# One block for both layers: semaphores cleared by GpSimd inside the first mixture, a join of five engines ahead of the last attention

## The chip, the core and the metric

The kernel runs on one core of one Trainium2 chip. The core has five engines with queues of their own: TensorE (PE, with its weight loads PEld), VectorE (DVE), ScalarE (ACT), GpSimd (POOL) and SyncE (SP). They wait for each other by semaphores only. The metric is the device time of one execution in microseconds, the median of the runs shown; lower is better.

## What is computed

An audio tower of two layers over 2048 tokens of width 256, in float32. Cut to what matters:

```python
h = tok(x)                                        # 16 segments of 128 tokens: softmax(x x^T / 16) x
h = h + attn0(layernorm(h))                       # 16 heads of 16, causal
h = h + moe0(layernorm(h))                        # 32 experts, top 4, at most 256 tokens each, plus a shared expert
h = h + attn1(layernorm(h))                       # one head of 256, causal
h = h + layernorm(h) + moe1(layernorm(h))         # 8 experts, top 2, at most 641 tokens each
return h
```

(In the last line the mixture adds its own input, the normalised h.) The mixtures pick experts by the token, so rows of tokens are scattered to places that are known only at run time.

## The kernel before

There are six phases, each written as one function that adds instructions for every engine: `setup`, `token_attention`, `head_attention` and `first_mixture` make the first layer, `last_attention` and `second_mixture` the second. Tokens go in 16 tiles of 128. Each engine's instructions are in the order in which the code is written, and an engine goes on to its next phase without waiting for the others, unless a semaphore says so.

Three things hold engines together. `done(eng, sem)` (L118 is its line) lets an engine drain, that is finish what it has started, and then increments a semaphore. `join(eng, sem, n)` does the same and then waits until n engines have. `settle` increments a semaphore without a drain (L113). Before `first_mixture` TensorE, ScalarE and VectorE join on `ha_done`. Semaphores are made by name, by `S("name")`, and each name takes a number of the hardware's.

Between the layers there is more. The first layer stands in one `nc.Block()`, the second in another. At the end of a block all five engines drain and meet in a barrier (L1765 in the profile, and L1772 at the end of the second). Then `S.clear()` runs: GpSimd drains and clears the numbers of all semaphores made so far (L50), and all engines meet in a second barrier (L51). Names made after that end in `_2`, and take the freed numbers from the lowest on.

In `first_mixture`, GpSimd first waits for the list of experts (`m0_listed`, from VectorE), loads the number of turns (L906), and stores zeros in the spare rows of `shares` with eight DMAs, two for each of the four slots v (L913, semaphores `m0_stored0` to `m0_stored3`). VectorE's `mine_of` (m_mine, L1086) and ScalarE's m_yw (L1022) wait for them before a slot is first used. Beside it TensorE, ScalarE and VectorE work on the shared expert. Then a loop goes over the active experts, four a turn, and for each GpSimd scatters two tiles of weighted rows to `shares` (L920). After the loop GpSimd waits until all of them have landed (L924).

In `last_attention` SyncE loads, tile by tile, four shares of each token from `shares` to la_ac (L1161); VectorE adds them to the residual (L1397 to L1405) and normalises; then come GpSimd's power for the norm, and TensorE.

Of the kernel before, what the change touches and what calls it, by code (L numbers as in the profile page):

```python
# [8 lines left out]
F32 = mybir.dt.float32  # L9
# [27 lines left out]
class Sems:  # L37
# [7 lines left out]
            self.made[name] = self.nc.alloc_semaphore(name + self.half)  # L45
        return self.made[name]

    def clear(self):

        self.nc.clear_and_free_semaphores(list(self.made.values()))  # L50
        self.nc.all_engine_barrier()  # L51
        self.made, self.half = {}, "_2"


class Tile:
# [763 lines left out]
def first_mixture(k):  # L819
# [2 lines left out]


    nc, S = k.nc, k.S
    TURN, SC = 4, CAP0 // P
    SG = 512 // P
    with nullcontext(k.tiles) as ctx:
# [29 lines left out]
        @block.sync  # L857
        def _(sp):

            for par in range(2):  # L860
                sp.wait_ge(S(f"r0_scattered{par}"), 16 * K0 * TILES // 2)
            sp.wait_ge(S("m0_listed"), 2)
            count = sp.value_load(turns[0:1, 0:1], min_val=1, max_val=E0 // TURN)

            def expert(at):
                return sp.value_load(order[0:1, at], min_val=0, max_val=top_e)

            def rows(e, v):
                sp.dma_start(x[:, v], rows_of[e]).then_inc(S(f"m0_x{v}"), 16)

            def weights(e, u):
                sp.dma_start(raw[:, u], k.io["moe0"][e]).then_inc(S(f"m0_raw{u}"), 16)

            for v in range(TURN):
                e = expert(slice(v, v + 1))
                rows(e, v)
                if v < 2:
                    weights(e, v)
            for v in range(2):
                sp.wait_ge(S("m0_cast"), v + 1)  # L880
                weights(expert(slice(v + 2, v + 3)), v)
            with sp.Fori(0, count) as i:
                for pair in range(TURN // 2):
                    both = [(i * TURN + v, v % 2, v) for v in (2 * pair, 2 * pair + 1)]
                    for m, u, v in both:

                        sp.wait_ge(S("m0_x_turned"), m + 1)
                        sp.wait_ge(S("m0_mine"), m + 1)
                        settle(sp, S("settled_sp"))
                        rows(expert(bass.ds(m + TURN, 1)), v)  # L890
                    for m, u, v in both:

                        sp.wait_ge(S("m0_cast"), m + 3)
                        settle(sp, S("settled_sp"))
                        weights(expert(bass.ds(m + TURN, 1)), u)
            for u in range(2):
                sp.wait_ge(S(f"m0_raw{u}"), (count * 2 + 2) * 16)
                settle(sp, S("settled_sp"))
            for v in range(TURN):
                sp.wait_ge(S(f"m0_x{v}"), (count + 1) * 16)  # L900
                settle(sp, S("settled_sp"))

        @block.gpsimd
        def _(pool):
            pool.wait_ge(S("m0_listed"), 2)
            count = pool.value_load(turns[0:1, 0:1], min_val=1, max_val=E0 // TURN)  # L906


            part = PAD0 // (TURN * SC)
            for v in range(TURN):  # L910
                for c in range(SC):
                    at = TOKENS * K0 + (v * SC + c) * part
                    pool.dma_start(k.shares[at:at + part, :], k.zeros[0:part, 0:D]).then_inc(S(f"m0_stored{v}"), 16)  # L913
            with pool.Fori(0, count) as i:
                for v in range(TURN):
                    m = i * TURN + v
                    pool.wait_ge(S("m0_y_weighted"), m * SC + SC)
                    settle(pool, S("settled_pool"))
                    for c in range(SC):
                        pool.indirect_dma_start(out=k.shares, out_offset=bass.IndirectOffsetOnAxis(ap=target[:, v, c:c + 1], axis=0),  # L920
                                                in_=yw[:, v, c, :], in_offset=None, bounds_check=TOKENS * K0 - 1,
                                                oob_is_err=False).then_inc(S(f"m0_stored{v}"), 16)
            for v in range(TURN):
                pool.wait_ge(S(f"m0_stored{v}"), (count + 1) * (16 * SC))  # L924

        @block.tensor
        def _(pe):
# [100 lines left out]
        def _(dve):  # L1028
# [67 lines left out]
            with dve.Fori(0, count) as i:  # L1096
                for pair in range(TURN // 2):
# [13 lines left out]
                    for m, u, v in both:  # L1111
                        lower(m + 2, u)
                        mine_of(m + 2, (v + 2) % TURN, i + (v + 2) // TURN)


def last_attention(k):

# [6 lines left out]
    with nullcontext(k.tiles) as ctx:  # L1124
# [30 lines left out]

        @block.sync
        def _(sp):
            def body(at):
                if a := at(0):
                    a.before(sp, S("la_added"), 2)  # L1160
                    sp.dma_start(ac[:, a.par], shares_of[bass.ts(a.t, P), :]).then_inc(S(f"la_ac{a.par}"), 16)  # L1161
                    if a.loop is None and a.const in (4, 5):

                        n = a.const - 3
                        sp.dma_start(k.raw[n - 1][:], k.io[f"w{n}"][0]).then_inc(S(f"m1_raw{n}"), 16)
                if r := at(5):
                    r.made(sp, S("la_z3"))
                    sp.dma_start(k.z1[bass.ts(r.t, P), :], z3[:, r.par]).then_inc(S(f"la_stored{r.par}"), 16)

                    r.made(sp, S("la_base"))  # L1170
                    sp.dma_start(k.out[bass.ts(r.t, P), :], base[:, r.par]).then_inc(S(f"la_out{r.par}"), 16)
            steps(sp, body, TILES, DEPTH, FIRST, TURN)
            for par in range(2):
                sp.wait_ge(S(f"la_stored{par}"), 16 * TILES // 2)
                sp.wait_ge(S(f"la_out{par}"), 16 * TILES // 2)

        @block.tensor
        def _(pe):
            def body(at):
                f, s, p, r = (at(n) for n in range(1, 5))  # L1180
                rr, ww = pair(r), pair(at(6))
# [60 lines left out]

        @block.scalar
        def _(act):
            act.preload_act_table(ACT.Exp)

            def body(at):
# [31 lines left out]

        @block.vector  # L1280
        def _(dve):
            dve.memset(k.count1[:], 0.0).then_inc(S("la_set"), 1)
            dve.wait_ge(S("la_set"), 1)

# [168 lines left out]

        @block.gpsimd
        def _(pool):
            def body(at):
                a, p, r, ww, w2 = at(0), at(3), at(4), pair(at(6)), pair(at(7))
                if r:
                    r.made(pool, S("la_z3"))
                    if r.const >= 2:  # L1460
                        pool.wait_ge(S(f"la_out{r.par}"), r.lap() * 16)
                    pool.tensor_tensor(base[:, r.par], k.h[:, r.t, :], z3[:, r.par], ALU.add).then_inc(S("la_base"), 1)
                for t, tag, made in ((a, "added", "a"), (p, "h", "h")):
                    if t:
                        t.made(pool, S(f"la_{tag}_ve"))
                        settle(pool, S("settled_pool"))
                        pool.tensor_tensor(k.rstd[:, bass.ds(t.t, 1)], k.mv[:, t.t, 1:2], k.nhalf[:], ALU.pow
                                           ).then_inc(S(f"la_{made}_rstd"), 1)

                for pr, t in ((ww, 0), (w2, 1)):  # L1470
                    if pr:
                        pr.made(pool, S("r1_to"))
                        pr.made(pool, S("r1_pay"), 2)
                        settle(pool, S("settled_pool"))
                        for n in range(K1):
                            pool.indirect_dma_start(out=k.table1, out_offset=bass.IndirectOffsetOnAxis(ap=to[:, pr.par, t, n:n + 1], axis=0),  # L1476
                                                    in_=pay[:, pr.par, t, n, :], in_offset=None, bounds_check=E1 * STRIDE1 - 1,
                                                    oob_is_err=False).then_inc(S(f"r1_scattered{pr.par}"), 16)
            steps(pool, body, TILES, DEPTH + 1, FIRST, TURN)
            for par in range(2):  # L1480
                pool.wait_ge(S(f"r1_scattered{par}"), 8 * K1 * TILES)
# [275 lines left out]
def build(nc, io, out, phases=None):  # L1757


    with ExitStack() as ctx:  # L1760
        k = Kernel(nc, ctx, io, out)
        allocate(k)
        with k.first_ctx:
            k.tiles = k.first_ctx
            with nc.Block() as k.block:  # L1765
                for phase in FIRST_LAYER:
                    phase(k)
            k.S.clear()
        with ExitStack() as k.tiles:

            k.raw = [k.sb(f"raw{n}", [P, FC1 * D], F32, k.tiles) for n in (1, 2)]
            with nc.Block() as k.block:  # L1772
                for phase in SECOND_LAYER:
                    phase(k)

# [44 lines left out]
```

## Time and profile before

| | us |
|---|---|
| median of 3 runs | 765.47 |
| the runs | 762.79, 765.51, 765.47 |
| the profiled execution | 763.75 |
| its span, first to last instruction | 761.7 |
| mean granted clock of TensorE | 0.917 of full speed |
| TensorE busy | 621.5 (82%) |
| VectorE busy | 487.6 (64%) |
| ScalarE busy | 354.7 (47%) |
| GpSimd busy | 329.9 (43%) |

The first mixture's work ends at about 354 us of the span, the last attention's first load is issued at 366.46. Waits, branches and drains belong to an engine's queue (written POOLq, SPq and so on) and are not counted as busy. A row gives what an instruction wrote and read as out<-in, the idle time of its engine before it in brackets, and what ended that idle time. A releaser is inferred: where the engine named had long been done, it was another.

### The profile page before, as it was taken

To read this page: it belongs to the slowest core of one execution; us is meant where nothing else is said; L and a number is where in the kernel's file an instruction comes from. 1 tells how busy PE (TensorE), PEld (TensorE's weight loads), DVE (VectorE), ACT (ScalarE), POOL (GpSimd) and SP (SyncE) were. 2 spreads that over 40 slices of the span, in tenths; PEclk is the share of its full clock that TensorE was granted. 3 is DMA by queue.
4 is the path that set the end of the run, shared out by engine and by line. 5 is a ranking of instruction groups with operands and counts; after the bars stand their busy time and mean duration, and the time that the engine had idled before them with its cause. 6 is when DMAs were issued, how large, how long until landed. Compare 5 with 4: busy or idle time off the path is not lost.

```text
span 761.7 us, 15594 instructions
## 1 busy us (share of the span) xinstructions
PE 621.5 (82%) x4737; PEld 559.3 (73%) x4737; DVE 487.6 (64%) x1616; ACT 354.7 (47%) x867; POOL 329.9 (43%) x351
## 2 busy tenths in 40 slices
PE   2869999999998476662399995089999999999994
PEld 2648988888887455552288773079999999999993
DVE  0854678777787686774389997145648557475461
ACT  1427777676665112542144442153726538356260
POOL 1220053535344441554025777532545555465513
PEclk9979999999997587998599997579999999999998
DMA  5499810000000033663374741214264352552412
GB/s 169 149 351 368 313 53 34 31 9 11 6 11 11 8 98 89 180 200 112 110 248 125 142 98 56 77 50 132 50 146 151 45 155 60 130 158 42 97 10 33
DMA packets 58336, 82.24 MB, mean 108 GB/s; under 512 B 14918, under 2 KB 46882, under 8 KB 56240
## 3 DMA queue, kind: packets, MB, share of 16 engines
q1 hardware_dynamic: 43056, 62.57, 26.7%
q0 software_dynamic: 14080, 17.15, 10.9%
q10 hardware_dynamic: 1152, 1.94, 0.9%
q8 instruction: 23, 0.38, 0.2%
q14 instruction: 25, 0.20, 0.1%
HBM read 46.13 MB, written 42.32 MB: 116 GB/s over the span
## 4 chain that ended last, share of the span: by engine, by line
PE 37%; DVE 6%; issue 4%; POOL 2%; DMA 2%; ACT 0%; SPq 0%; POOLq 0%; DVEq 0%
PE psum L1594 15%; PE psum L1618 15%; PE psum L1218 2%; PE psum L1633 2%; POOL table L1476 1%; PE psum L1231 1%; DMA m_slots<-table 1%; DVE la_statsa L1289 1%; DVE la_ac L1401 1%; DVE la_ac L1397 1%; DVE residual L1415 1%; DMA table<-la_pay,la_to 1%; DMA la_ac<-shares 1%; PE psum L1611 0%; PE psum L1211 0%
## 5 line engine op out<-in xcount | busy, mean ns | idle before, releaser
L1572 POOL DMA_INDIRECT out<-m_yw,m_slots x48 | 73.6, 1533 | 94.9 <-DVE m_yw L1728 82.9
L797 POOL DMA_INDIRECT rows<-ha_row,ha_to x64 | 64.7, 1011 | 95.3 <-DVE ha_row L689 74.8
L1618 PE MATMUL psum<-m_w2h,m_hh 128*128 128x256 f32 x320 | 92.4, 289 | 0.0
L1618 PE MATMUL psum<-m_w2h,m_hl 128*128 128x256 f32 x320 | 90.2, 282 | 0.0
L1618 PE MATMUL psum<-m_w2l,m_hh 128*128 128x256 f32 x320 | 90.1, 282 | 0.0
L1736 DVE TENSOR_TENSOR m_hl<-m_hf,m_hh 128x644 fp32r<-128x644 f32 x64 | 53.1, 829 | 40.2 <-ACT m_hh L1682 38.3
L1561 POOL DMA_INDIRECT m_x<-z,m_slots x48 | 57.2, 1191 | 45.2 <-DMA m_slots<-table 33.0
L1676 ACT ACTIVATE m_hf<-psum 128x644 f32<-128x644 f32 x64 | 45.1, 704 | 65.0 <-PE psum L1594 65.0
L547 ACT ACTIVATE ha_probs<-psum,ha_shift 128x128 f32<-128x128 f32 x256 | 73.2, 382 | 0.0
L459 PEld LDWEIGHTS psum<-ha_v,ha_pT 128*128 128x128 f32 x512 | 66.6, 203 | 2.6 <-issue 2.0
L459 PE MATMUL psum<-ha_v,ha_pT 128*128 128x17 f32 x512 | 66.6, 263 | 0.1
L614 DVE TENSOR_REDUCE ha_shift<-psum 128x4 f32<-128x512 f32 x64 | 42.8, 674 | 36.1 <-PE psum L437 35.9
L1618 PEld LDWEIGHTS psum<-m_w2h,m_hh 128*128 128x128 f32 x320 | 60.6, 189 | 1.5 <-DVE m_hl L1736 1.4
L1618 PEld LDWEIGHTS psum<-m_w2l,m_hh 128*128 128x128 f32 x320 | 60.3, 189 | 0.0
L1618 PEld LDWEIGHTS psum<-m_w2h,m_hl 128*128 128x128 f32 x320 | 60.2, 188 | 0.0
L1728 DVE TENSOR_SCALAR m_yw<-psum,m_slots 128x256 f32<-128x256 f32 (+1 forms) x48 | 23.0, 480 | 53.0 <-PE psum L1618 52.7
L540 ACT COPY ha_pT<-psum 128x512 f32<-128x512 f32 x64 | 38.1, 595 | 28.3 <-PE psum L449 27.4
L1594 PE MATMUL psum<-m_xh,m_w1h 128*128 128x322 f32 x256 | 50.1, 318 | 1.0 <-DVE m_xl L1749 1.0
L920 POOL DMA_INDIRECT shares<-m_yw,m_target x32 | 31.6, 988 | 43.3 <-ACT m_yw L1022 36.0
L1594 PE MATMUL psum<-m_xl,m_w1h 128*128 128x322 f32 x256 | 48.9, 314 | 0.0
L1594 PE MATMUL psum<-m_xh,m_w1l 128*128 128x322 f32 x256 | 48.8, 313 | 0.0
L1682 ACT CAST m_hh<-m_hf 128x644 fp32r<-128x644 f32 x64 | 46.8, 732 | 2.4
(267 smaller groups left out, 1565.8 us busy)
## 6 DMA issues: line engine op xcount, KB each, us to landing
raw<-in_w SPq DMA_DIRECT2D x16, 1024.0 KB, 5.0
rows<-zeros SPq DMA_DIRECT2D x4, 2176.0 KB, 16.7
shares<-zeros SPq DMA_DIRECT2D x4, 2048.0 KB, 17.1
la_ac<-shares SPq DMA_DIRECT2D x16, 512.0 KB, 4.7
m_x<-rows SPq DMA_DIRECT2D x20, 272.0 KB, 3.1
m_raw<-in_moe SPq DMA_DIRECT2D x20, 192.0 KB, 2.4
ta_xin<-in_x SPq DMA_DIRECT2D x16, 128.0 KB, 2.2
residual<-in_x SPq DMA_DIRECT2D x16, 128.0 KB, 2.2
```

Source lines behind the costliest of these rows:

```text
L459: mm = pe.matmul(bank[B_O][:, head * (HEAD + 1):(head + 1) * (HEAD + 1)], pT[:, g, n * P:(n + 1) * P], v[:, t.par, head], start=True, stop ...
L540: act.copy(pT[:, g], bank[B_PT][:]).then_inc(S("ha_pT"), 1)
L547: e_ = act.activation(probs[:, t.par, c * P:(c + 1) * P], bank[B_S + g][:, n * P:(n + 1) * P], ACT.Exp, bias=shift[:, t.par, c:c + 1])
L614: dve.tensor_reduce(shift[:, t.par, c], bank[B_S + g][:].rearrange("p (n q) -> p n q", n=4), AX.X, ALU.max, negate=True).then_inc(S("ha_sh ...
L797: pool.indirect_dma_start(out=k.rows0, out_offset=bass.IndirectOffsetOnAxis(ap=to[:, c_.par, n:n + 1], axis=0), in_=row[:, c_.par], in_off ...
L1561: pool.indirect_dma_start(out=x[0:n, x_.par, c, :], out_offset=None, in_=k.z1, in_offset=bass.IndirectOffsetOnAxis(ap=slots[0:n, x_.par, c ...
L1572: pool.indirect_dma_start(out=k.out, out_offset=bass.IndirectOffsetOnAxis(ap=slots[0:n, c_.par, c, 0:1], axis=0), in_=yw[0:n, c, :], in_of ...
L1594: mm = pe.matmul(bank[B_H + 2 * (f % 2) + s][:, 0:HALF], w[:, d, f * P:(f + 1) * P], part[:, d, s * HALF:(s + 1) * HALF], start=j == 0 and ...
L1618: mm = pe.matmul(bank[B_Y + c % 2][0:n, 0:D], part[:, f, c * P:c * P + n], w[:, f], start=f == 0 and j == 0, stop=f == FC1 - 1 and j == 2)
L1676: act.activation(hf[:, f % HB].rearrange("p (s n) -> p s n", s=2), k.psum[:, B_H + 2 * (f % 2):B_H + 2 * (f % 2) + 2, 0:HALF], ACT.Silu).t ...
L1682: act.copy(hh[:, f], hf[:, f % HB]).then_inc(S("m1_hh"), 1)
L1736: dve.tensor_tensor(hl[:, f], hf[:, f % HB], hh[:, f].bitcast(F32), ALU.subtract).then_inc(S("m1_hl"), 1)
```

## The change

Both layers stand in one block. `S.clear` takes a list of names, frees and clears these, and has no barrier. GpSimd's part of `first_mixture` moves to the end of the function, unchanged but for its head and its end: at its head it waits for `m0_listed`, as before, for `sp_past`, which SyncE increments when it no longer needs the scatters' semaphores, and for `ha_done`, and then clears the semaphores of the phases before (`past`: all but `ha_done` and those of `settle`); at its end stand `settle` and `done` on `m0_done`. In `last_attention` the other four engines begin with a join on `m0_done`, and GpSimd with a wait for it.

```diff
-    def clear(self):
-
-        self.nc.clear_and_free_semaphores(list(self.made.values()))
-        self.nc.all_engine_barrier()
-        self.made, self.half = {}, "_2"
+    def clear(self, names):
+
+        self.nc.clear_and_free_semaphores([self.made.pop(n) for n in names])
+        self.half = "_2"
...
     nc, S = k.nc, k.S
+
+    past = [n for n in S.made if n != "ha_done" and not n.startswith("settled")]
...
             for par in range(2):
                 sp.wait_ge(S(f"r0_scattered{par}"), 16 * K0 * TILES // 2)
+            sp.sem_inc(S("sp_past"), 1)
             sp.wait_ge(S("m0_listed"), 2)
...
-        @block.gpsimd
-        def _(pool):
-            pool.wait_ge(S("m0_listed"), 2)
-            count = pool.value_load(turns[0:1, 0:1], min_val=1, max_val=E0 // TURN)
...
+        @block.gpsimd
+        def _(pool):
+            pool.wait_ge(S("m0_listed"), 2)
+            pool.wait_ge(S("sp_past"), 1)
+            pool.wait_ge(S("ha_done"), 3)
+            S.clear(past)
+            count = pool.value_load(turns[0:1, 0:1], min_val=1, max_val=E0 // TURN)
...
+            for v in range(TURN):
+                pool.wait_ge(S(f"m0_stored{v}"), (count + 1) * (16 * SC))
+            settle(pool, S("settled_pool"))
+            done(pool, S("m0_done"))
...
         @block.sync
         def _(sp):
+            join(sp, S("m0_done"), 5)
             def body(at):
                 if a := at(0):
                     a.before(sp, S("la_added"), 2)
...
         @block.tensor
         def _(pe):
+            join(pe, S("m0_done"), 5)
...
         @block.scalar
         def _(act):
+            join(act, S("m0_done"), 5)
             act.preload_act_table(ACT.Exp)
...
         @block.vector
         def _(dve):
+            join(dve, S("m0_done"), 5)
             dve.memset(k.count1[:], 0.0).then_inc(S("la_set"), 1)
...
         @block.gpsimd
         def _(pool):
+            pool.wait_ge(S("m0_done"), 5)
             def body(at):
                 a, p, r, ww, w2 = at(0), at(3), at(4), pair(at(6)), pair(at(7))
...
-        with k.first_ctx:
-            k.tiles = k.first_ctx
-            with nc.Block() as k.block:
-                for phase in FIRST_LAYER:
-                    phase(k)
-            k.S.clear()
-        with ExitStack() as k.tiles:
-
-            k.raw = [k.sb(f"raw{n}", [P, FC1 * D], F32, k.tiles) for n in (1, 2)]
-            with nc.Block() as k.block:
+        k.tiles = k.first_ctx
+        with nc.Block() as k.block:
+            for phase in FIRST_LAYER:
+                phase(k)
+            k.first_ctx.close()
+            with ExitStack() as k.tiles:
+
+                k.raw = [k.sb(f"raw{n}", [P, FC1 * D], F32, k.tiles) for n in (1, 2)]
                 for phase in SECOND_LAYER:
                     phase(k)
```

GpSimd's row, where the first mixture begins (rows<- is the last row scatter of the head attention, shares<-zeros the stores of zeros; ISA rows are small commands without a tile; drains and waits have no rows of their own). Before:

```order
L788 TENSOR_TENSOR rstd<-mv,nhalf 128x1
L797 DMA rows<-ha_row,ha_to 8192x272 x8
L903 UNCONDITIONAL_BRANCH
L906 TENSOR_LOAD m_turns
L906 ISA x2
L913 DMA shares<-zeros 32x256 x8
L914 UNCONDITIONAL_BRANCH
```

The same place in the changed kernel:

```order
L787 TENSOR_TENSOR rstd<-mv,nhalf 128x1
L796 DMA rows<-ha_row,ha_to 8192x272 x8
L1094 UNCONDITIONAL_BRANCH
L50 ISA x3
L1100 TENSOR_LOAD m_turns
L1100 ISA x2
L1107 DMA shares<-zeros 32x256 x8
L1108 UNCONDITIONAL_BRANCH
```

Three clears (L50), each with a drain ahead of it, now stand between the row scatters and the stores of zeros: the numbers of `past` lie in three runs, of 23, 59 and 1, where the clear before took one run of 123.

GpSimd's row, where the first mixture ends and the last attention begins. Before:

```order
L920 DMA shares<-m_yw,m_target 8448x256 x2
L914 REGISTER_ALU
L914 COMPARE_AND_BRANCH
L924 ISA
L1765 UNCONDITIONAL_BRANCH
L50 ISA
L1454 UNCONDITIONAL_BRANCH
L1467 TENSOR_TENSOR rstd<-mv,nhalf 128x1 x5
```

In the changed kernel:

```order
L1114 DMA shares<-m_yw,m_target 8448x256 x2
L1108 REGISTER_ALU
L1108 COMPARE_AND_BRANCH
L1118 ISA
L1465 UNCONDITIONAL_BRANCH
L1479 TENSOR_TENSOR rstd<-mv,nhalf 128x1 x5
```

The branch to the block's end (L1765) and the clear (L50) are gone. GpSimd's drain stays in the program: before at the block's end, now in `done` on `m0_done`, in both cases behind the waits for `m0_stored0` to `m0_stored3`. SyncE's row there, from the end of its waits to the first loads of the last attention. Before:

```order
L882 REGISTER_ALU
L882 COMPARE_AND_BRANCH
L897 ISA
L900 ISA
L1765 UNCONDITIONAL_BRANCH
L1156 UNCONDITIONAL_BRANCH
L1161 DMA la_ac<-shares 128x1024 x5
```

In the changed kernel:

```order
L884 REGISTER_ALU
L884 COMPARE_AND_BRANCH
L899 ISA
L902 ISA
L1163 UNCONDITIONAL_BRANCH
L1169 DMA la_ac<-shares 128x1024 x5
```

One branch less stands ahead of the loads, and the wait ahead of the first one is for `m0_done` in place of two barriers.

## Rows read from the trace of the kernel before

**Rows 1.** the page's chain that ended last, by engine: shares of the span
```profile
PE 37%; DVE 6%; issue 4%; POOL 2%; DMA 2%; ACT 0%; SPq 0%; POOLq 0%; DVEq 0%
```

**Rows 2.** the chain in order of time, 340 to 372: start, us, what
```profile
366.40 0.06 issue
366.46 3.90 DMA la_ac<-shares
```

**Rows 3.** timeline, 345 to 382: start, us, engine, line, [idle before]
```profile
353.91 0.97 POOL L920 DMA_INDIRECT shares<-m_yw,m_target  x1 [0.30 <-issue]
...
374.42 0.69 PE L1197 MATMUL psum<-ident,la_z 128*128 128x128 f32 x2 [24.09 <-DVE la_z L1448]
```

**Rows 4.** line L924, GpSimd's wait: ns min/median/max, first and last start
```profile
L924 POOLq EVENT_SEMAPHORE  x2: 17/30/43, 354.4 to 356.1; - x2
```

**Rows 5.** line L1765, end of the first block: ns, first and last start
```profile
L1765 ACTq DRAIN  x1: 814/814/814, 350.5 to 350.5; - x1
...
L1765 DVEq DRAIN  x1: 28/28/28, 353.3 to 353.3; - x1
...
L1765 POOLq DRAIN  x1: 8564/8564/8564, 356.4 to 356.4; - x1
```

**Rows 6.** waits of SyncE's queue, 350 to 372 us: total us, times, longest
```profile
SPq L1765 <- PEq L1765: 10.9, 1, 10.9
```

**Rows 7.** line L50, the clear: ns, first and last start
```profile
L50 POOLq DRAIN  x1: 243/243/243, 365.2 to 365.2; - x1
L50 POOLq EVENT_SEMAPHORE_RANGE_CLEAR  x1: 700/700/700, 365.4 to 365.4; - x1
```

**Rows 8.** line L51, the barrier after the clear
```profile
L51 SPq EVENT_SEMAPHORE  x1: 17/17/17, 366.4 to 366.4; - x1
```

**Rows 9.** line L118, `done`, from 260 to 270 us
```profile
L118 DVEq DRAIN  x1: 261/261/261, 266.8 to 266.8; - x1
```

**Rows 10.** timeline of TensorE, 262 to 303 us
```profile
267.16 0.21 PE L929 MATMUL psum<-count,ones_bf 128*128 128x32 bf16 x1 [2.11 <-DVEq L118]
```

**Rows 11.** line L1772, the end of the program
```profile
L1772 POOLq DRAIN  x1: 5287/5287/5287, 756.2 to 756.2; - x1
```

**Rows 12.** line L797, the row scatters of head attention
```profile
L797 POOL DMA_INDIRECT rows<-ha_row,ha_to x64: 970/975/1237, 97.8 to 271.8; - x64
```

**Rows 13.** line L1476, the table scatters of last attention
```profile
L1476 POOL DMA_INDIRECT table<-la_pay,la_to x32: 971/980/2797, 410.4 to 482.7; - x32
```

**Rows 14.** the page's costliest groups: ... xcount | busy us, mean ns
```profile
L1572 POOL DMA_INDIRECT out<-m_yw,m_slots x48 | 73.6, 1533 | 94.9 <-DVE m_yw L1728 82.9
...
L1561 POOL DMA_INDIRECT m_x<-z,m_slots x48 | 57.2, 1191 | 45.2 <-DMA m_slots<-table 33.0
...
L920 POOL DMA_INDIRECT shares<-m_yw,m_target x32 | 31.6, 988 | 43.3 <-ACT m_yw L1022 36.0
```

**Rows 15.** tile m_turns, 262 to 300 us: writer and readers
```profile
L1055 DVE TENSOR_SCALAR m_turns<-m_up3i x1: 153/153/153, 274.4 to 274.4; 128x1 int32<-128x1 int32 x1
L906 POOLq TENSOR_LOAD <-m_turns x1: 503/503/503, 274.6 to 274.6; - x1
```

**Rows 16.** timeline of GpSimd, 262 to 303 us
```profile
275.93 4.02 POOL L913 DMA_DIRECT2D shares<-zeros  x8 [3.21 <-issue]
```

**Rows 17.** line L913, the stores of zeros: from issue to landing
```profile
DMA to landing us min/median/max: 3.0/3.0/3.0
```

**Rows 18.** timeline of VectorE, 262 to 303 us
```profile
293.40 0.23 DVE L1086 SCALAR_TENSOR_TENSOR m_mine<-m_x,m_order_f 128x16 f32<-128x16 f32 x1
...
294.55 0.22 DVE L1086 SCALAR_TENSOR_TENSOR m_mine<-m_x,m_order_f 128x16 f32<-128x16 f32 x1
```

**Rows 19.** windows, 274 to 284: busy us of PE, PEld, DVE, ACT, POOL
```profile
274.00:284.00 10.00, 7.43 (x32) 6.06 (x32) 7.38 (x16) 0.75 (x2) 4.02 (x8) 0.83 0.60 177
```

**Rows 20.** timeline of GpSimd, 478 to 484 us
```profile
479.64 2.80 POOL L1476 DMA_INDIRECT table<-la_pay,la_to  x1 [0.30 <-issue]
```

**Rows 21.** timeline of VectorE, 478 to 484 us
```profile
479.31 2.29 DVE L1702 TENSOR_TENSOR m_w1l<-raw,m_w1h 128x2048 fp32r<-128x2048 f32 x1 [3.36 <-ACT m_w1h L1657]
```

More of the change, by code:

```diff
@@ L901, in _ @@
                 settle(sp, S("settled_sp"))
-        @block.gpsimd
-        def _(pool):
-            pool.wait_ge(S("m0_listed"), 2)
-            count = pool.value_load(turns[0:1, 0:1], min_val=1, max_val=E0 // TURN)
[L909 to L924, printed above, removed]
         @block.tensor
@@ L1113, in _ @@
                         mine_of(m + 2, (v + 2) % TURN, i + (v + 2) // TURN)
+        @block.gpsimd
[5 more added lines that the diff above has]
+            count = pool.value_load(turns[0:1, 0:1], min_val=1, max_val=E0 // TURN)
+            part = PAD0 // (TURN * SC)
+            for v in range(TURN):
+                for c in range(SC):
+                    at = TOKENS * K0 + (v * SC + c) * part
+                    pool.dma_start(k.shares[at:at + part, :], k.zeros[0:part, 0:D]).then_inc(S(f"m0_stored{v}"), 16)
+            with pool.Fori(0, count) as i:
+                for v in range(TURN):
+                    m = i * TURN + v
+                    pool.wait_ge(S("m0_y_weighted"), m * SC + SC)
+                    settle(pool, S("settled_pool"))
+                    for c in range(SC):
+                        pool.indirect_dma_start(out=k.shares, out_offset=bass.IndirectOffsetOnAxis(ap=target[:, v, c:c + 1], axis=0),
+                                                in_=yw[:, v, c, :], in_offset=None, bounds_check=TOKENS * K0 - 1,
+                                                oob_is_err=False).then_inc(S(f"m0_stored{v}"), 16)
+            for v in range(TURN):
+                pool.wait_ge(S(f"m0_stored{v}"), (count + 1) * (16 * SC))
+            settle(pool, S("settled_pool"))
+            done(pool, S("m0_done"))
 def last_attention(k):
```

## The prediction

> **What bounds the kernel now.** The page comes first. Its chain puts most of the time on TensorE and VectorE lines of the layers themselves [rows 1], and none of it on the border between the two layers. That is a gap in the view: the chain in order of time starts at 366.40 us, just ahead of the first load of the last attention, and goes no further back [rows 2]. So the border is read from other views. The last scatter of the first mixture is issued by GpSimd at 353.91, and TensorE is idle for 24.09 us until 374.42 [rows 3]. In that hole GpSimd sees its stores landed at 356.1 [rows 4], and then executes one drain at the end of the first block, from 356.4 and for 8.564 us, so until 364.96 [rows 5]. ScalarE's and VectorE's drains at the same line are long over (350.5 and 353.3, 814 and 28 ns) [rows 5]. The wait view of SyncE's queue names TensorE's queue for SyncE's 10.9 us [rows 6], but TensorE too stood at that line; what came last is GpSimd's drain. Then come GpSimd's second drain (243 ns), the clear of 123 semaphores (700 ns) and the second barrier, which SyncE leaves at 366.4 [rows 7, 8]; its first load is issued at 366.46 [rows 2]. So the border costs some 10.4 us between landed stores and first load: 8.56 in one drain, 1.5 after it, and 0.3 ahead of it.
>
> **The change part by part.** *At the border.* Both barriers, the clear and its drain go. In their place GpSimd ends the first mixture with `done`, which is again a drain, now with a semaphore increment, behind the same waits for the same stores; the other four engines drain and wait as well, long before it. The long drain is therefore not removed by what the code says; it only has another line. After it, one increment reaches SyncE. That hand-off has a row: at the join ahead of the first mixture VectorE's drain starts at 266.8, takes 261 ns, and TensorE's first matmul behind it starts at 267.16 [rows 9, 10], 0.1 us later. So of 366.46 - 364.96 = 1.50 us about 0.1 stays, and 1.4 us goes. ScalarE's table load and VectorE's memset that follow the barrier today are done long before la_ac lands, and stay covered. Ahead of the drain a branch gives way to one increment; of the 0.3 us there [rows 4, 5] that may take or add a little, and I count nothing. What is late next is the same chain, 1.4 us earlier: load, VectorE, TensorE; no later step is tied to an absolute time, so 1.4 us reaches the end.
>
> How long the drain is behind the changed code is the unknown that matters. The kernel shows two drains of GpSimd behind indirect DMAs: 8.564 us here and 5.287 us at the end of the program [rows 5, 11]. Its bounds are from 0.243 us, the drain that follows a drain [rows 7], up to the 8.564 itself and somewhat over. I take 8.56, unchanged, since it is the same place behind the same stores. If the work behind it were in proportion to the DMAs issued since the drain before, the change would shorten it, because a drain is put in between; but the two rows speak against that. The 8.564 us come after 64 row scatters, 8 stores and 32 weighted scatters, 104 DMAs; the 5.287 us come after 32 + 48 + 48 = 128 [rows 12 to 14, 16]. More DMAs, and the shorter drain.
>
> *In the first mixture.* GpSimd now waits for m0_listed, sp_past and ha_done, and then drains and clears three times (83 semaphores, in three runs of consecutive numbers) before it loads the turn count and issues its eight stores of zeros. sp_past costs SyncE one increment ahead of a wait that ends with the VectorE step at 274.4 anyway [rows 15], so nothing. Queued behind the clear on GpSimd are the eight stores; VectorE's m_mine waits for them two by two, then ScalarE's m_yw and VectorE's later laps. Today the load of the count starts at 274.6 and the stores at 275.93, eight in 4.02 us, 3.0 us each to landing [rows 15 to 17]. The new work in front is a drain, taken at the longest row of its kind, 8.56 us, three clears at most as long as the clear of 123, 3 x 0.70 = 2.10, and two drains that follow a drain, 2 x 0.243 = 0.49: together 11.15 us. The first pair of stores, issued by 275.93 + 0.5 today, then lands at 276.43 + 11.15 + 3.0 = 290.6 us, and VectorE needs it at 293.40; the second pair lands at 291.6 and is needed at 294.55 [rows 18]. That leaves 2.8 us, so the whole of it is hidden under the shared expert's work on TensorE and VectorE. If that cover were gone, each further us of the drain would be a us of time. A drain shorter than 8.56 us there changes nothing. The bounds of this part are thus 0 and, with a drain longer than any seen, more than 0; below nothing is excluded, as the stores can't come earlier than today.
>
> *The sum.* 0 + (-1.4) us. Against the profiled execution that is 763.75 - 1.4 = 762.35 us; that execution lay 1.7 us under the median of the three runs, 765.47, which itself moved between 762.79 and 765.51. Against the median: 765.47 - 1.4 = **764.1 us**. About 0.5% (3.8 us) is what a measurement of this kernel can tell from no change, so the forecast lies within it.
>
> **The rivals.** *A shorter drain at the border.* GpSimd now drains once at about 274.6 us, behind the 64 row scatters; only 8 + 32 = 40 DMAs remain for the drain at m0_done. By count that would be 8.56 x 40/104 = 3.29 us, 5.27 less, and the time 765.47 - 1.4 - 5.27 = 758.8 us. As short as the final drain (5.287) it would give 760.8; gone to 0.243 us, 755.8. For it: a drain that directly follows a drain is short [rows 7], so something is worked off. Against it: the counts above, and that both long drains come right behind scatters, as this one still will.
>
> *Slower, by the stores of zeros.* The place is VectorE's m_mine at 293.40, the price is the overrun of GpSimd's drain, and it decides from a drain of 8.56 + 2.8 = 11.4 us. Nothing ran beside the two long drains, while VectorE is busy 7.38 of the 10 us from 274 to 284 [rows 19]. GpSimd's work can stretch under VectorE: the scatter at 479.64 took 2.80 us, against a median of 980 ns of its line, under a VectorE operation of 2.29 us [rows 13, 20, 21]. Stretched by the same factor, 2797/980 = 2.85, the drain takes 24.4 us, the stores come 24.4 - 11.4 = 13.0 us late, and the time is 765.47 - 1.4 + 13.0 = 777.1 us; over the time before it is from a drain of 12.8 us on. The Trainium skill (page "SBUF — State Buffer", section "SBUF: two separate sides") has the rule for it: the port pair that VectorE and GpSimd share is an exclusive lock for a whole instruction, so GpSimd can't write descriptors while such a VectorE operation runs. By that rule the change ends at this rival's time; the trace agrees at 479.64, and at 275.93 it does not, where eight stores ran at 0.5 us each beside VectorE's work [rows 16, 19]. That row, and the 64 scatters of the head attention, none of which took more than 1237 ns against a median of 975 [rows 12], are why I give it little.
>
> *The change doesn't do what it says.* A join of five engines could cost what the barriers cost, 1.5 us, and the time stays 765.5 us. The hand-off of 0.1 us [rows 9, 10] speaks against it; it would be a case of "same" all the same.
>
> **How the numbers follow.** Drain unchanged, 1.4 us gained: 0.60. The join gives nothing: 0.06. A drain shorter by over 2.4 us, so that the gain passes 3.8 us: 0.27. The stores late enough to pass the time before: 0.07, nearly all of it over 3.8 us slower. So faster by over 0.5%: 0.27; within: 0.67; slower: 0.06. The range reaches down to just under the drain by count, 758.8, hence 757.5, and up to the forecast's own bound, the join that gives nothing at 765.5 with the 1.5 us by which runs of one kernel differ here, hence 767.0. The forecast's own range, drain unchanged, is 762 to 766.
>
> **What would show it.** In the changed profile: GpSimd's drain at m0_done of 8 to 9 us with SyncE's first la_ac load within 0.2 us of its end (before: 1.5); no barrier line between the layers; GpSimd's drain, three clears and then the eight stores between 274 and 293 us; VectorE's m_mine still about 19 us after m_turns, with no wait for the stores ahead of it. A border drain of 3 to 6 us makes me wrong on the fast side; m_mine waiting for GpSimd's stores makes me wrong on the slow side. Should the drain keep its length and the time still fall by more than 4 us, the gain is somewhere I did not look.

## The result, and the profile after

The changed kernel takes 756.11 us (median of six runs, 753.27 to 758.5) where the kernel before takes 764.65 (six runs, 758.46 to 765.51): ratio 0.9904, 95% interval 0.9877 to 0.9931 (the quotient of the two medians, 0.9888, lies in it). The forecast was 764.1 in a range from 757.5, with "no change that can be told" as the likeliest case. The time lies below the range, and the likeliest case was wrong.

The profiled execution took 756.23 us with a span of 754.5, before 763.75 and 761.7. Its chain of waits, which before began behind the border [rows 1, 2], now runs through it. By engine, as shares of the span:

```profile
PE 59%; DVE 19%; issue 11%; DMA 4%; POOL 3%; ACT 2%; POOLq 1%; DVEq 1%; SPq 0%; ACTq 0%
```

The same chain in order of time at the border (start, us, what):

```profile
351.35 0.97 POOL shares L1114
352.32 0.31 issue
352.62 2.22 DMA shares<-m_yw,m_target
354.91 0.05 issue
355.00 0.06 issue
355.07 3.34 POOLq L117
358.43 3.52 DMA la_ac<-shares
```

This is the whole border: the last scatter lands at 352.62 + 2.22 = 354.84, GpSimd drains from 355.07, and the first load goes out at 358.43. That is 3.58 us from landing to load, where the trace before has 10.33 (356.13 to 366.46). The lines of `done` (L117), from 345 to 365 us, answer to [rows 5] (ns min/median/max, first and last start):

```profile
L117 ACTq DRAIN  x1: 822/822/822, 349.2 to 349.2; - x1
...
L117 DVEq DRAIN  x1: 39/39/39, 352.0 to 352.0; - x1
...
L117 POOLq DRAIN  x1: 3332/3332/3332, 355.1 to 355.1; - x1
```

The drains of ScalarE and VectorE are what they were, early and short. GpSimd's took 3332 ns, not 8564. What follows it, in the timeline from 352 to 359 us:

```profile
358.43 0.81 SPq L1169 DMA_DIRECT2D la_ac<-shares  x2
```

The drain ends at 355.07 + 3.33 = 358.40, and SyncE's load follows 0.03 us later; before it took 1.50 [rows 2, 5]. The early part of the change, on GpSimd's lines (the clears, the stores of zeros, the end of the program; [rows 7, 16, 17, 11] before):

```profile
L50 POOLq DRAIN  x3: 53/99/137, 274.4 to 275.3; - x3
L50 POOLq EVENT_SEMAPHORE_RANGE_CLEAR  x3: 44/160/351, 274.5 to 275.3; - x3
...
L1107 POOL DMA_DIRECT2D shares<-zeros x8: 511/516/581, 276.8 to 280.3; - x8
...
L1776 POOLq DRAIN  x1: 5285/5285/5285, 748.9 to 748.9; - x1
```

Three drains (289 ns together) and three clears (555 ns) are over in 1.0 us. The stores of zeros start at 276.8, and VectorE's m_mine, which waits for them, stands in the timeline with no idle time ahead of it, 1.9 us earlier than before [rows 18]:

```profile
291.50 0.22 DVE L1065 SCALAR_TENSOR_TENSOR m_mine<-m_x,m_order_f 128x16 f32<-128x16 f32 x1
```

Of the 7.28 us by which the span is shorter (761.74 to 754.46), 10.33 - 3.58 = 6.75 lie at the border. The other two parts cancel in part: the last store landed 1.28 us earlier (356.13 to 354.85), and from the first load to the end the changed kernel takes 0.75 us longer. Of the 1.28, some 0.8 is there before anything that the change touches: the drain that ends GpSimd's token attention starts at 46.7 us, before at 47.5. No step of the change explains either part.

### The profile page after: what moved, and what is told of

Its sections match the earlier page's. It is cut to its first block, busy times and chain, and to the rows that moved or that the text cites. A ratio compares the mean times of both kernels' runs of the same rounds, so it can differ in the third digit from the quotient of the medians.

```text
span 754.5 us, 15582 instructions
## 1 busy us (share of the span) xinstructions
PE 624.1 (83%) x4737; PEld 560.7 (74%) x4737; DVE 487.8 (65%) x1616; ACT 355.5 (47%) x867; POOL 329.7 (44%) x351
## 3 DMA queue, kind: packets, MB, share of 16 engines
q10 hardware_dynamic: 1152, 1.94, 0.9%
## 4 chain that ended last, share of the span: by engine, by line
PE 59%; DVE 19%; issue 11%; DMA 4%; POOL 3%; ACT 2%; POOLq 1%; DVEq 1%; SPq 0%; ACTq 0%
PE psum L1606 16%; PE psum L1630 16%; PE psum L458 4%; PE psum L448 3%; PE psum L433 2%; PE psum L511 2%; PE psum L1227 2%; PE psum L1645 2%; DVE ha_shift L613 1%; PE psum L527 1%; DMA residual<-in_x 1%; PE psum L955 1%; DVE ha_q L746 1%; PE psum L436 1%; POOL table L1488 1%
```

## The experiments

The question was why one drain fell from 8.56 to 3.33 us. Theory A: a drain of GpSimd costs a fixed price for each DMA that GpSimd has issued since its last drain; what the next drain would cost is called the debt below. Theory B: the clear with its own drain drops that debt, unpaid. Theory C: the barrier and its drain go with the block, and the join's drain is of a cheaper sort. "Border" below is the time from the last landed store to the first la_ac load, in the trace of each run; the ratios are to the kernel before on the same chip.

| run | border us | GpSimd's drain there, ns | last drain, ns | median us | ratio, 95% interval |
|---|---|---|---|---|---|
| before | 10.33 | 8564 | 5287 | 764.65 | |
| changed | 3.58 | 3332 | 5285 | 756.11 | 0.9904 (0.9877 to 0.9931) |
| x1_drain_only | 5.10 | 3327 | 5282 | 755.75 | 0.9897 (0.9858 to 0.9937) |
| x2_two_blocks | 3.84 | 3332 | 5281 | 754.16 | 0.9892 (0.9868 to 0.9917) |
| x6_clear_late | 1.47 | 58 | 5287 | 751.66 | 0.9856 (0.9826 to 0.9887) |
| x10_one_clear | 1.94 | 58 | 5292 | 753.89 | 0.9917 (0.9885 to 0.9949) |
| x3_join_no_drain | 0.26 | none | 5292 | 750.51 | 0.9849 (0.9817 to 0.9882) |
| x5_no_long_drain | 0.26 | none | 536 | 754.05 | 0.9894 (0.9869 to 0.9918) |
| x8_expert_drains | 3.58 | 3332 | 539 | 750.33 | 0.9859 (0.9834 to 0.9884) |
| x9_clear_at_end | 0.26 | none | 57 | 747.70 | 0.9830 (0.9796 to 0.9864) |

An interval is 2 to 3 us wide to either side, so neighbours in the table aren't told apart by their ratios. The durations in the traces are what tells them apart. Times in us aren't to be compared across experiments either: the expectations start from the first chip, where the kernel before took 764.65, and on the other chips it took 760.02 to 762.36.

**The drain alone.** The kernel before, with one line added:

```diff
             pool.wait_ge(S("m0_listed"), 2)
+            pool.drain()
             count = pool.value_load
```

> The kernel before, with one plain drain of GpSimd added at the head of its part of the first mixture, behind the wait for m0_listed. Nothing is cleared there; both blocks, both barriers and the late clear stay. Theory A (a drain settles what the DMAs since the last drain have left, whatever it takes itself; the clear is beside the point): the drain at the border falls from 8.56 us to the 3.3 us of the changed kernel, and the time by 5.2 us, to about 759.5. Theory B (not a drain but the clear of the scatters' semaphores shortens the later drain): the border drain stays 8.56 us and the time 764.7. Theory C (a drain at a block's end is long, one in `done` is short): as B. The added drain itself: 5.3 us by count (64 of 104 DMAs), 0.1 us as in the changed kernel; hidden in both cases.

GpSimd's lines (the added drain, the block's end):

```profile
L906 POOLq DRAIN  x1: 5292/5292/5292, 274.4 to 274.4; - x1
...
L1766 POOLq DRAIN  x1: 3327/3327/3327, 355.4 to 355.4; - x1
```

One hidden drain gives the whole 5.2 us. It took 5292 ns behind 64 scatters and left 3327 for the 40 DMAs after it: 8564 was the sum of the two, paid at the wrong place. Block, barriers and late clear all stand, so C falls. It also shows that a plain drain pays (5292 ns) where the changed kernel's drain ahead of its clears, at the same place, took 99.

**The early clear, with two blocks.** The changed kernel without the join; each layer has its own block again, with the barrier at its end and no clear behind it:

```diff
-            settle(pool, S("settled_pool"))
-            done(pool, S("m0_done"))
...
-            join(sp, S("m0_done"), 5)
...
-        with nc.Block() as k.block:
-            for phase in FIRST_LAYER:
-                phase(k)
-            k.first_ctx.close()
...
+        with k.first_ctx:
+            k.tiles = k.first_ctx
+            with nc.Block() as k.block:
+                for phase in FIRST_LAYER:
+                    phase(k)
...
+            with nc.Block() as k.block:
                 for phase in SECOND_LAYER:
                     phase(k)
```

> The changed kernel with its early clear, but with two blocks again: no join on m0_done, the drain and barrier at the first block's end as before, and no clear after it. Theories A and B: the drain at the block's end takes 3.3 us, and the time is that of the changed kernel plus at most 0.3 us for the barrier, about 756.3; of the 1.4 us at the border nearly all is the late clear and the second barrier, not the block. Theory C: the drain at the block's end takes 8.56 us again and the time is about 761.5.

(The joins of the other engines and GpSimd's wait for `m0_done` go in the same way.) The block's end and SyncE's first load behind it (lines; then SyncE's timeline):

```profile
L1770 POOLq DRAIN  x1: 3332/3332/3332, 354.8 to 354.8; - x1
```

```profile
358.32 5.81 SPq L1166 DMA_DIRECT2D la_ac<-shares  x3
```

The border is 3.84 us, 0.26 more than with the join. So of the 1.5 us that the changed kernel saves at the border beside the long drain, a barrier in place of the join is 0.26, and the late clear with its drain and the second barrier is the rest: 5.10 - 3.84 = 1.26.

**The clears at the border.** The changed kernel with `S.clear(past)` and its two waits moved from the head of GpSimd's first mixture to its end, just ahead of `done`, and one more semaphore increment on each engine behind its join (the line `S("m0_done")` only makes that semaphore before numbers are freed):

```diff
-            pool.wait_ge(S("sp_past"), 1)
-            pool.wait_ge(S("ha_done"), 3)
-            S.clear(past)
             count = pool.value_load
...
             settle(pool, S("settled_pool"))
+            pool.wait_ge(S("sp_past"), 1)
+            pool.wait_ge(S("ha_done"), 3)
+            S("m0_done")
+            S.clear(past)
             done(pool, S("m0_done"))
```

> The changed kernel, with the waits for sp_past and ha_done and the clears moved from the head of GpSimd's part to its end, just ahead of `done` on m0_done; one increment more behind each engine's join. Theory A: no drain lies between the row scatters and the border, so the first drain there takes about 8.5 us again, and the three clears add 0.6 us: 764.7 - 1.4 + 0.5 = about 763.8. Theory B: the clears drop the backlog, so that only the first drain, ahead of the first clear, can be long: 8.5 us if it counts, and then as A; if that drain is as short as at 274 us in the changed kernel (0.1 us), the border takes under 1 us and the time is about 753.5. Theory C: under 1 us as well, 753.5.

```profile
L50 POOLq DRAIN  x3: 53/98/125, 356.2 to 357.0; - x3
L50 POOLq EVENT_SEMAPHORE_RANGE_CLEAR  x3: 44/158/351, 356.3 to 357.1; - x3
...
L117 POOLq DRAIN  x1: 58/58/58, 357.2 to 357.2; - x1
```

All 104 DMAs lie behind this place, and still the drains take 98, 125, 53 and 58 ns. For the clear B is right: nothing is paid, neither there nor later. The border is 1.47 us, shorter than in the changed kernel, although three clears now lie on the path; "under 1 us" had been expected.

**One clear and nothing else.** To see whether this needs the rest of the change, the kernel before with one unused semaphore cleared where GpSimd has seen its stores landed:

```diff
                 pool.wait_ge(S(f"m0_stored{v}"), (count + 1) * (16 * SC))
+            settle(pool, S("settled_pool"))
+            S.nc.clear_and_free_semaphores([S.nc.alloc_semaphore("spare")])
```

> The kernel before, with nothing added but one unused semaphore cleared by GpSimd when its last store of the first mixture has landed. If the whole effect of the change is GpSimd's backlog, and a clear drops all 104 transfers of it, the border's long drain falls from 8.56 to about 0.06 us with about 0.2 us for the clear ahead of it, and the border from 10.33 to about 2.0 us: 764.65 - 8.3 = 756.3 us, ratio 0.989. If the long drain needs the early clear or the join to shrink, nothing changes: 764.65 us.

```profile
L926 POOLq DRAIN  x1: 78/78/78, 350.9 to 350.9; - x1
L926 POOLq EVENT_SEMAPHORE_RANGE_CLEAR  x1: 47/47/47, 351.0 to 351.0; - x1
...
L1767 POOLq DRAIN  x1: 58/58/58, 351.1 to 351.1; - x1
```

It doesn't: 78 + 47 + 58 ns stand where 8564 stood, and the border is 1.94 us with both barriers and the late clear still in it. Whether the clear drops the debt or the drain that the helper puts ahead of it (which is already short) was not parted.

**What a DMA costs.** The changed kernel with plain drains in four more places (ahead of the clears, behind the stores of zeros, behind the table scatters, and once an expert in the second mixture), so that each pays for a known number:

```diff
+            pool.drain()
             S.clear(past)
...
+            for v in range(TURN):
+                pool.wait_ge(S(f"m0_stored{v}"), 16 * SC)
+            pool.drain()
...
                 pool.wait_ge(S(f"r1_scattered{par}"), 8 * K1 * TILES)
+            pool.drain()
...
+                        if c == 0:
+                            pool.drain()
+                        settle(pool, S("settled_pool"))
```

> The changed kernel with more plain drains of GpSimd, each behind waits for the landing of what it issued: ahead of the early clear (64 row scatters), after the eight stores of zeros, after the last attention's table scatters (32), and in the second mixture ahead of each expert's scatters (about 6 gathers and 6 scatters each, 12 gathers the first time). Theory A by count, 82 ns for each DMA since the last drain: 5.3, 0.7, 2.6 us at the border (32), 2.6, and about 1.0 us in the second mixture; the final drain 0.5 us in place of 5.3, so 4.8 us less at the end. Theory B: these drains are short where a clear has gone before and change nothing later; the final drain stays 5.3 us. Theory C: all are short but the one at the program's end, which stays 5.3 us.

In order: behind 64 scatters, 8 stores, 32 weighted scatters (the border), 32 table scatters, 12 and at last 6 gathers and scatters of an expert, and the 6 left at the end:

```profile
L1099 POOLq DRAIN  x1: 5292/5292/5292, 271.2 to 271.2; - x1
...
L1111 POOLq DRAIN  x1: 708/708/708, 284.4 to 284.4; - x1
...
L117 POOLq DRAIN  x1: 2659/2659/2659, 350.5 to 350.5; - x1
...
L1498 POOLq DRAIN  x1: 2655/2655/2655, 473.8 to 473.8; - x1
...
L1590 POOLq DRAIN  x8: 536/1026/1030, 510.8 to 726.3; - x8
...
L1784 POOLq DRAIN  x1: 536/536/536, 743.2 to 743.2; - x1
```

For plain drains A holds as a law, with one exception that has its own experiments below: from 6 DMAs (536 ns) to the 104 of [rows 5] (8564 ns) a drain costs (8564 - 536) / 98 = 82 ns for each, and some 45 ns besides. 8, 12, 32, 40, 44 and 64 give 701, 1029, 2669, 3325, 3653 and 5293 by it, and 708, 1026, 2655, 3332, 3652 and 5292 were measured. Plain stores, row scatters, gathers and adding scatters cost alike. At the border GpSimd has just waited for all of them to land, so it is not the transfers that the drain waits for. The kernel's one time was 745.7 us.

**No drain at the border.**

```diff
-            done(pool, S("m0_done"))
+            pool.sem_inc(S("m0_done"), 1)
```

> The changed kernel with GpSimd's drain at m0_done taken out: a plain increment there, still behind the waits for all its stores. If the whole border gap behind the landed stores is that drain, then 3.3 us go: landed stores to first load falls from 3.6 to about 0.3 us, and the time from 756.1 to about 752.8. The final drain stays 5.3 us, or grows if the 40 DMAs that nobody drained are carried on: by 82 ns each then to 8.6 us, and nothing is gained. Rival (the drain only covers other work that would be waited for anyway): the first load comes as late as before.

SyncE's timeline, and GpSimd's line at the end of the program:

```profile
353.23 0.81 SPq L1169 DMA_DIRECT2D la_ac<-shares  x2
```

```profile
L1776 POOLq DRAIN  x1: 5292/5292/5292, 743.4 to 743.4; - x1
```

The border is 0.26 us. The waits for `m0_stored0` to `m0_stored3` are all that the join needs; the drain behind them was a price for nothing. The last drain, with 40 more DMAs behind it, did not grow.

**Where the last drain's debt can be hidden.** Two kernels drain once an expert in the second mixture: x8_expert_drains on top of the changed kernel, x5_no_long_drain on top of x3_join_no_drain.

```diff
                             c_.before(pool, S("m1_added"), 1, ALL)
                         settle(pool, S("settled_pool"))
+                        if c == 0:
+                            pool.drain()
+                        settle(pool, S("settled_pool"))
```

> The kernel of the run before, with no drain at m0_done, and in the second mixture one plain drain of GpSimd ahead of each expert's scatters, where it is idle. At the border 3.3 us go; the first drain in the second mixture pays for 40 + 32 + 12 = 84 DMAs, 84 x 82 ns = 6.9 us at about 505 us, beside GpSimd's idle time, later ones 1.0 us each, and the final drain 0.5 us in place of 5.3. Sum 756.1 - 3.3 - 4.8 = 748.0 us. If the first drain is not hidden, up to 4 us less gain.

> The changed kernel with only the drains in the second mixture added, one ahead of each expert's scatters: the border is that of the changed kernel (3.3 us of drain), the final drain falls from 5.3 to 0.5 us, so 756.1 - 4.8 = 751.3 us. If the final drain is not a backlog but a fixed cost of the program's end, 756.1.

x8's lines, the drains in the mixture and the last one:

```profile
L1585 POOLq DRAIN  x8: 536/1026/3652, 510.8 to 726.3; - x8
...
L1779 POOLq DRAIN  x1: 539/539/539, 743.1 to 743.1; - x1
```

x8 went as expected. x5 missed by 6 us. Its drains, and GpSimd's and VectorE's timelines behind the first of them:

```profile
L1585 POOLq DRAIN  x8: 536/1026/6925, 512.7 to 734.8; - x8
```

```profile
536.98 1.31 POOL L1573 DMA_INDIRECT m_x<-z,m_slots  x1 [5.76 <-DMA m_slots<-table]
...
541.17 2.96 POOL L1573 DMA_INDIRECT m_x<-z,m_slots  x1 [0.30 <-issue]
544.44 0.95 POOL L1573 DMA_INDIRECT m_x<-z,m_slots  x1 [0.30 <-issue]
545.70 0.88 POOL L1573 DMA_INDIRECT m_x<-z,m_slots  x1 [0.31 <-issue]
550.60 1.64 POOL L1587 DMA_INDIRECT out<-m_yw,m_slots  x1 [4.02 <-issue]
```

```profile
541.03 2.29 DVE L1717 TENSOR_TENSOR m_w1l<-raw,m_w1h 128x2048 fp32r<-128x2048 f32 x1 [0.58 <-ACT m_w1h L1672]
...
550.55 0.69 DVE L1764 TENSOR_TENSOR m_xl<-psum,m_xh 128x512 fp32r<-128x512 f32 x1 [5.20 <-ACT m_xh L1706]
```

And its chain that ended last, from 540 to 552 us:

```profile
541.17 7.60 DMA m_x<-z,m_slots
```

Without the drain at the border the first one in the mixture pays for 40 + 44 DMAs: 6925 ns (the law gives 6.93), 3.27 more than in x8. That makes GpSimd late with the next expert's gathers. They run from 536.98 to 546.58, in x8, where the first load is 1.66 us earlier, from 530.46 to 538.87. One of them starts under VectorE's 2.29 us operation and takes 2.96 us; its rows have landed only at 548.77, as the chain shows; the next drain ends at 549.78, 3.2 us after the last gather where 1.03 is the price of 12; and VectorE stands 5.20 us for the gathered rows. In the one trace of each the second layer took 6.8 us longer (396.65 us from the first load to the last landed row, x8 389.83). Why that second drain was long is open: it began at 543.92 with two gathers still to be written, the last of them landed at 549.24, and the drain ended 0.54 us later, so a wait for landing fits, but no run tests it. A debt that is moved is not a debt that is gone, and the new place has to have room for it.

**The law's exception.** The last drain takes 5.29 us behind 128 DMAs, half of what the law gives, and that row misled the forecast. Two kernels add one plain drain to the changed kernel, between the border's and the last: x7_drain_after_tables at the end of the last attention, x11_first_expert ahead of the first expert's adding scatters.

```diff
                 pool.wait_ge(S(f"r1_scattered{par}"), 8 * K1 * TILES)
+            pool.drain()
```

```diff
+                        if c == 0 and c_.loop is None and c_.const == 0:
+                            pool.drain()
+                        settle(pool, S("settled_pool"))
```

> The changed kernel with one plain drain after the last attention's 32 table scatters and none in the second mixture, where 96 DMAs follow. The final drain of 5.28 us is worth 64 DMAs at 82 ns, though 128 lie behind it; this tells why. If the backlog only ever holds about 64, or if the second mixture works some of it off by itself, the final drain stays 5.3 us. If something that holds 128 fills up once and is emptied by half, it never fills here, and the final drain takes 96 x 82 ns = 7.9 us, so the time is up to 2.6 us longer than the changed kernel's.

> The changed kernel with one plain drain on GpSimd in the second mixture, ahead of the first expert's adding scatters only. 44 transfers lie behind it since the border's drain: 3.65 us there, partly beside the expert's work. 84 transfers then lie behind the last drain. If the price counts all of them at 82 ns, the last drain takes 6.9 us; if at most some 64 of them are still owed whatever came before, it takes about 5.1 to 5.3 us. The time is not what is asked here: about 756 us by either.

x7's added and last drain, then x11's (their times, 755.42 and 757.95 us, were taken once each):

```profile
L1494 POOLq DRAIN  x1: 2668/2668/2668, 478.2 to 478.2; - x1
...
L1777 POOLq DRAIN  x1: 5113/5113/5113, 747.6 to 747.6; - x1
```

```profile
L1585 POOLq DRAIN  x1: 3652/3652/3652, 516.4 to 516.4; - x1
...
L1779 POOLq DRAIN  x1: 6913/6913/6913, 748.8 to 748.8; - x1
```

So behind the same eight experts 84 DMAs cost the full 6.91 us, but 96 cost 5.11, 128 cost 5.29 (before) and 168 cost 5.29 (x3_join_no_drain). It isn't a ceiling of 64, since 84 and, in the first layer, 104 were paid in full. By the law 5.11 and 5.29 us are 62 and 64 DMAs, so about as many are left whether 96, 128 or 168 came before. It looks as if something lowers the debt where it would pass some number between 84 and 96 of these gathers and scatters; that is a reading of these runs that no run tests. No gather or scatter of the second mixture shows it as a long time of its own (none is over 1.66 us), and what it is stays open.

**Neither debt paid.** x3_join_no_drain with one unused semaphore cleared at GpSimd's very end:

```diff
             pool.wait_ge(S("m1_added"), E1 * ALL)
+            S.nc.clear_and_free_semaphores([S.nc.alloc_semaphore("spare")])
```

> The changed kernel without the drain at GpSimd's join, and with one unused semaphore cleared by GpSimd at its very end, before the block's own drain. If a clear drops GpSimd's whole backlog of transfers for a fixed price, the last drain falls from 5.29 to about 0.06 us, at about 0.2 us for the clear with its own drain: 750.5 - 5.29 + 0.06 + 0.2 = 745.5 us, and the ratio to before is about 0.978. If the clear only spares the drains of the first layer, or if its own drain pays the backlog, the last 5.3 us stay: 750.5 us.

```profile
L1589 POOLq DRAIN  x1: 58/58/58, 744.8 to 744.8; - x1
L1589 POOLq EVENT_SEMAPHORE_RANGE_CLEAR  x1: 47/47/47, 744.9 to 744.9; - x1
...
L1777 POOLq DRAIN  x1: 57/57/57, 745.0 to 745.0; - x1
```

From the last landed row to the end the trace has 0.48 us, where x3_join_no_drain has 5.71: the 5.2 us are gone as expected. The median, 747.70, is 2.2 over the 745.5 expected. From the first load to the last landed row the profiled execution of x9_clear_at_end took 392.21 us, that of x3_join_no_drain 389.95; why is open, and the other chip doesn't explain it, as the kernel before was 1.5 us faster there (760.02 to 761.56). At a ratio of 0.9830 (0.9796 to 0.9864) it is faster than the kernel before and, by the intervals, than the changed one (0.9877 to 0.9931); from x3_join_no_drain, x6_clear_late and x8_expert_drains the intervals don't tell it apart.

## Why the prediction was wrong, step by step

- **"I take 8.56, unchanged"** is the step that failed. It measured 3.332 us, and the missing 5.23 us are most of the gain. The forecast had this as a rival, "by count", with 3.29 us and 758.8; the law puts 40 DMAs at 3.325. What spoke against it was one comparison, 104 DMAs and 8.564 us against 128 and 5.287 [rows 5, 11]. The first of the two is on the law and the second is its exception. Two rows are enough to state a proportion or to doubt it, not to refute it: either of them could be the odd one, and the kernel before has no third drain behind DMAs to tell which. That the diff puts a drain in between was seen, and 0.27 was too low a chance for it. The rival had the right number by a way that is only half right, though: it let the drain at 274.6 us work the scatters' debt off. In x1_drain_only a plain drain there does so, for 5292 ns; in the changed kernel the drain there took 99 ns, and x6_clear_late and x10_one_clear show that the clear with its drain drops the debt unpaid.
- **The 1.4 us of the barriers and the clear** came as said: 1.50 became 0.03, so 1.47 us; another 0.05 went ahead of the drain (0.27 became 0.22), where nothing had been counted. x2_two_blocks and x1_drain_only part the 1.52 into 0.26 for a barrier against a join and 1.26 for the late clear, its drain and the second barrier. The rival that the join gives nothing is out.
- **The early part is hidden**: so it was, but its size was wrong. 11.15 us had been counted, and it took 1.0, since the drain ahead of a clear pays nothing (99 ns). In x1_drain_only, where a plain drain there does pay 5.29 us, it was hidden too, and the price was 3.27 below the 8.56 that had been allowed for.
- **The slower rival** did not come. Its price was a drain stretched by VectorE; x1_drain_only's took 5292 ns beside a VectorE busy 4.20 us of 6, x4_drains' the same 5292, and the law gives 5293. The Trainium skill (page "SBUF — State Buffer", section "SBUF: two separate sides") has GpSimd and some VectorE operations lock each other out for a whole instruction; here the trace agrees for the issue of one gather (at 541.17 in x5_no_long_drain, 2.96 us under an operation of 2.29), and does not show it for a drain.
- **The sum** with the measured terms is 765.47 - 5.23 - 1.47 = 758.8 us, and 756.11 was measured. The 2.7 us between are within the spread, and no step of the change was found in them: the kernel before itself ran between 758.46 and 765.51, and by the ratio the gain is 7.3 us (5.3 to 9.4), where the two terms give 6.7. The range began at 757.5, only 1.3 us under the rival that came true, which was too little for such a spread; the forecast put the difference between runs at 1.5 us, where its three runs lay 2.7 apart.

## What to carry to other kernels

Where GpSimd issues DMAs, look at every drain of GpSimd in the trace and count its DMAs since the drain ahead: here each costs 82 ns at the next plain drain, also when it has long landed. Put that drain where GpSimd has nothing to do and nobody waits for it, or leave it out where waits on the DMAs' own semaphores already say what is needed; a clear of one unused semaphore ahead of it made it cost 58 ns here. And if a row seems to refute a simple proportion, measure the proportion by itself before it is dropped: one exception decided this forecast.

## What the runs showed of the hardware that was not expected

- A plain drain of GpSimd costs about 45 ns and 82 ns for each DMA that GpSimd issued since its last drain or clear, of any kind seen here (6 to 104 DMAs, 536 to 8564 ns, but for the last point below). The 45 is what is left of a fit; drains with no DMA behind them took 40 to 243 ns between clears and barriers. Drains right behind GpSimd's arithmetic are another matter: the one at 46.7 us takes 714 ns in the changed kernel with no DMA behind it.
- Clearing semaphores on GpSimd, with the drain that the helper puts ahead, drops that debt: 78 and 47 ns for 104 DMAs in x10_one_clear, 58 and 47 for 168 in x9_clear_at_end, and the next plain drain takes 57 or 58 ns.
- A clear's time follows the length of its run of numbers: 1, 23, 59 and 123 semaphores took 44, 160, 351 and 700 ns (changed kernel and before).
- Behind the second mixture 96 to 168 DMAs cost only 5.1 to 5.3 us at the last drain, while 84 cost 6.9. The cause is open.
